# Second key part ahead of the first scores, last row sets on VectorE, output weights rounded on GpSimd

### Which function is being tuned?

```python
hd, rep = 32, 4                                   # 16 heads, 4 key/value heads, window 128, 16 meta keys
x = x + layernorm(attention(layernorm(x)))        # x is (2, 2048, 512) f32
#   q = rope(x @ Wq + bq); k, v = split(x @ Wkv + bkv); k = rope(k)
#   per block of 128 queries: keys = 16 meta keys + the last 128 keys, causal
#   y = softmax(q k^T / sqrt(hd)) v;  y @ Wo + bo
x = x + layernorm(moe(layernorm(x)))              # 8 experts (top 2) and a shared one, 512 -> 128 -> 512, gelu
```

### What does the change do?

It reorders the opening. TensorE issues fewer filling products; it turns set 3 in the middle of the first key part, before that part's last product; and it computes the second key part before the first scores instead of after them. ScalarE empties the whole first query projection, and the first query block's rotation is shared by GpSimd (its cosine product) and VectorE (the rest), out of SBUF instead of PSUM. The pieces of the first load stand in another order. Sets 4 and 5 are normalised on VectorE in chunk 3 instead of on GpSimd in chunk 2. The output weights' high part is rounded on GpSimd instead of on ScalarE.

```diff
@@ -73,9 +73,9 @@
 EMPTIED_AMID = [4, 12]
 
 
-EARLY = [("x_halo", (P, E)), ("x0", (P, E)), ("ident", (P, P)), ("x_meta", (META, E)), ("w_k", (P, KC, P)), ("x1", (P, E)), ("b_col", (P, 2, PARTS)),
-         ("cs0_0", (P, 2, K_COLS[0].stop - K_COLS[0].start)), ("w_q0", (P, KC, P)), ("w_q1", (P, KC, P)), ("mask_0", (P, WINDOW)),
-         ("cs0_1", (P, 2, K_COLS[1].stop - K_COLS[1].start)), ("w_q2", (P, KC, P)), ("w_q3", (P, KC, P)), ("w_v", (P, KC, P)), ("xb", (P, 2, E)),
+EARLY = [("x_halo", (P, E)), ("x0", (P, E)), ("ident", (P, P)), ("x_meta", (META, E)), ("w_k", (P, KC, P)), ("x1", (P, E)), ("w_q0", (P, KC, P)),
+         ("b_col", (P, 2, PARTS)), ("cs0_0", (P, 2, K_COLS[0].stop - K_COLS[0].start)), ("w_q1", (P, KC, P)), ("w_q2", (P, KC, P)), ("mask_0", (P, WINDOW)),
+         ("w_q3", (P, KC, P)), ("cs0_1", (P, 2, K_COLS[1].stop - K_COLS[1].start)), ("w_v", (P, KC, P)), ("xb", (P, 2, E)),
          ("mask_1", (P, TILES - 1, WINDOW)), ("cs1", (P, 2, GROUPS[1].stop - GROUPS[1].start)), ("wo", (P, REP, E)), ("gate", (P, KC, EXPERTS)),
          ("lower", (P, EXPERTS, EXPERTS)), ("b_down", (BOT, UNITS))]
 EARLY_SHAPE = dict(EARLY)
@@ -109,7 +109,7 @@
 
 def turns():
 
-    uses = [(("xT", 0), "t0"), (("xT", 1), "t1"), (("xT", 2), "t2"), (("k", 0), "s0"), (("xT", 3), "s2"),
+    uses = [(("xT", 0), "t0"), (("xT", 1), "t1"), (("xT", 2), "t2"), (("xT", 3), "s2"), (("k", 0), "s0"),
             (("q_first", 0), "y"), (("q", 1), "t0")]
     late = {0: [("k", 1), ("q", 2)],
             1: [("q", 3)],
...
...
...
...
@@ -428,7 +428,9 @@
                 return psum_of(use)
 
             def x_transposes(n):
-                bank = take("xT", n)
+                turn_rows(n, take("xT", n))
+
+            def turn_rows(n, bank):
                 pe.wait_ge(xn_ready[n], 1)
                 rows = rows_of(n)
                 for c in range(KC):
@@ -443,7 +445,7 @@
 
                 return lambda xT, c: tile_pairs(xT, Q_AT[group])[:, c, :, 0:P]
 
-            def projection(use, m, moving, n, newest):
+            def projection(use, m, moving, n, newest, next_rows=None):
 
                 bank = take(*use)
                 rows = bank[:, 0:n] if use[0] not in ("q", "q_first") else bank[:, 0:n].rearrange("p (i n) -> p i n", i=2)
@@ -454,6 +456,8 @@
                 pe.wait_ge(w_lo_ready[m], 1)
                 for c in range(KC):
                     nc.tensor.matmul(rows, w_lo[:, m, c, :], moving(xT_hi, c), start=False, stop=False)
+                if next_rows is not None:
+                    turn_rows(3, next_rows)
                 wait_emptied(pe, ("xT", newest))
                 for c in range(KC):
                     last = nc.tensor.matmul(rows, w_hi[:, m, c, :], moving(xT_lo, c), start=False, stop=(c == KC - 1))
@@ -463,7 +467,8 @@
                 cols = K_COLS[part]
                 if part == 2:
                     pe.wait_ge(meta_copied, 2)
-                projection(("k", part), K_PART, columns(cols), cols.stop - cols.start, K_SETS[part])
+                next_rows = None if part else take("xT", 3)
+                projection(("k", part), K_PART, columns(cols), cols.stop - cols.start, K_SETS[part], next_rows)
 
             def value_rows(group):
                 cols = GROUPS[group]
@@ -578,13 +583,15 @@
             pe.wait_ge(warm_set, 1)
             keep_busy(16)
             pe.wait_ge(ld_eye, 16)
-            for n in range(3):
-                x_transposes(n)
-                keep_busy(2)
+            x_transposes(0)
+            x_transposes(1)
+            keep_busy(2)
+            x_transposes(META_SET)
+            keep_busy(1)
             keys(0)
-            x_transposes(3)
             queries(0)
             queries(1)
+            keys(1)
 
             for c in SLOTS:
                 scores(c)
@@ -597,8 +604,6 @@
                     queries(5)
                 if c in OUT_LOW:
                     out_low(OUT_LOW.index(c))
-                if c == 0:
-                    keys(1)
                 if c < 2:
                     queries(c + 2)
                 if c == 2:
@@ -759,10 +764,6 @@
                 act.wait_ge(ld_w[m], 16)
                 copy(w_hi[:, m, :, :], w_raw[:, m, :, :]).then_inc(w_hi_ready, 1)
 
-            def wo_high(half):
-                act.wait_ge(ld_wo, 16)
-                copy(wo_hi[:, HALVES[half], :], wo_raw[:, HALVES[half], :]).then_inc(wo_hi_ready, 1)
-
             def xT_high(n):
                 wait_full(act, ("xT", n))
                 copy(xT_place(xT_hi, n), xT_in_bank(n)).then_inc(xTh_ready, 1)
@@ -789,10 +790,10 @@
                     act.wait_ge(q_roped, n - 2)
                 nc.scalar.activation(q_rows[:, n % 2, :], psum_of(use)[:, 0:QCOLS], ACT.Identity, bias=b_col[:, 0, m:m + 1]).then_inc(emptied["q"], 1)
 
-            def empty_second_queries():
+            def empty_lead_queries():
                 use = ("q_first", 0)
                 wait_full(act, use)
-                nc.scalar.activation(q_second_rows[:, :], psum_of(use)[:, P:2 * P], ACT.Identity, bias=b_col[:, 0, Q_PART:Q_PART + 1]).then_inc(q_second_moved, 1)
+                nc.scalar.activation(q_lead_rows[:, :], psum_of(use)[:, 0:QCOLS], ACT.Identity, bias=b_col[:, 0, Q_PART:Q_PART + 1]).then_inc(q_lead_moved, 1)
 
             def empty_values(half):
                 blocks = slice(half * BLOCKS // 2, (half + 1) * BLOCKS // 2)
@@ -868,10 +869,11 @@
             w_high(Q_PART)
             xT_high(3)
             w_high(Q_PART + 1)
+            act.wait_ge(ld_bcol, 16)
+            empty_lead_queries()
             w_high(Q_PART + 2)
+            empty_queries(1)
             w_high(Q_PART + 3)
-            act.wait_ge(ld_bcol, 16)
-            empty_queries(1)
             w_high(V_PART)
 
             for c in SLOTS:
@@ -906,10 +908,6 @@
                     widen_inverses(c // REP - 1)
                 if c and c not in EMPTIED_AMID:
                     empty_p(c - 1)
-                if c in (2, 4):
-                    wo_high(c // 4)
-                if c == 1:
-                    empty_second_queries()
                 if c == 13:
                     y_high(2)
                 for e in DOWN_SLOTS.get(c, []):
@@ -1003,7 +1001,9 @@
                 pool.wait_ge(w_hi_ready, SPLIT_ORDER.index(m) + 1)
                 nc.gpsimd.tensor_tensor(w_lo[:, m, :, :], w_raw[:, m, :, :], w_hi[:, m, :, :].bitcast(F32), ALU.subtract).then_inc(w_lo_ready[m], 1)
 
-            def wo_low(half):
+            def wo_parts(half):
+                pool.wait_ge(ld_wo, 16)
+                nc.gpsimd.tensor_copy(wo_hi[:, HALVES[half], :], wo_raw[:, HALVES[half], :]).then_inc(wo_hi_ready, 1)
                 pool.wait_ge(wo_hi_ready, half + 1)
                 nc.gpsimd.tensor_tensor(wo_lo[:, HALVES[half], :], wo_raw[:, HALVES[half], :], wo_hi[:, HALVES[half], :].bitcast(F32), ALU.subtract).then_inc(wo_lo_ready, 1)
 
@@ -1029,15 +1029,17 @@
                     pool.wait_ge(loaded, 16)
                 rope(q_place(n), rows, swap, table[:, 0], table[:, 1], q_swapped, n, q_roped)
 
+            def scale_first_queries():
+                cols = slice(BLOCK_AT[0], BLOCK_AT[0] + P)
+                pool.wait_ge(q_lead_moved, 1)
+                for n in range(2):
+                    if cols.stop > K_COLS[n].start and cols.start < K_COLS[n].stop:
+                        pool.wait_ge(ld_cs0[n], 16)
+                nc.gpsimd.tensor_tensor(qT[:, 0, 0, 0:P], q_lead_rows[:, 0:P], cs[0][:, 0, cols], ALU.mult).then_inc(q_first_scaled, 1)
+
             def rope_second_queries():
                 cols = slice(BLOCK_AT[2], BLOCK_AT[2] + P)
-                pool.wait_ge(q_second_moved, 1)
-                rope(qT[:, 0, 0, P:2 * P], q_second_rows[:, :], q_second_swap[:, :], cs[0][:, 0, cols], cs[0][:, 1, cols], q_second_swapped, 1, q_second_roped)
-
-            def normalise_in(n):
-                pool.wait_ge(rs_in, n + 1)
-                wait_full(pool, ("xT", SET_OF[SET_OF.index(n) - 2]))
-                nc.gpsimd.tensor_scalar(xn_rows(n), x_rows(n), mv_in[:, n, 0:1], rs_in_sb[:, n:n + 1], ALU.subtract, ALU.mult).then_inc(xn_ready[n], 1)
+                rope(qT[:, 0, 0, P:2 * P], q_lead_rows[:, P:2 * P], q_lead_swap[:, P:2 * P], cs[0][:, 0, cols], cs[0][:, 1, cols], q_second_swapped, 1, q_second_roped)
 
             def copy_meta():
 
@@ -1059,10 +1061,11 @@
             rsqrt_in(0)
             rsqrt_in(1)
             rsqrt_in(2)
+            rsqrt_in(3)
             w_low(K_PART)
-            rsqrt_in(3)
             w_low(Q_PART)
             w_low(Q_PART + 1)
+            scale_first_queries()
             w_low(Q_PART + 2)
             rope_queries(1)
 
@@ -1074,17 +1077,14 @@
                 if c == 1:
                     w_low(V_PART)
                 if c == 2:
+                    rsqrt_in(4)
                     rope_second_queries()
-                    rsqrt_in(4)
-                    normalise_in(4)
                     rsqrt_in(5)
-                    normalise_in(5)
```

(51 more changed lines are left out.)

### What did one profiled run look like?

One profiled execution on the slowest core, in us unless ns is written; L12 is line 12 of the kernel. 1 busy time (PEld: TensorE's weight loads), 2 busy tenths in 40 slices (PEclk: granted clock), 3 DMA queues, 4 the chain that ended last, 5 costly groups with the idle time before them and its releaser, 6 DMA issues.

```text
span 149.7 us, 3214 instructions; the slowest of 8 cores (148.3 to 149.7 us)
## 1 busy us (share of the span) xinstructions
PE 138.0 (92%) x1147; PEld 111.6 (75%) x1147; DVE 108.4 (72%) x332; ACT 90.4 (60%) x239; POOL 71.6 (48%) x82
## 2 busy tenths in 40 slices
PE   6988999988999989999997999999999999999960
PEld 4757888855798748876675679999988888787840
DVE  1786789985566686989899679628958254868783
ACT  3077578999675785688969372046685416473321
POOL 0274899999486553900354185410583032360221
PEclk9999999999999999999999999999999999999995
DMA  4899980550000000099600000230005200000034
GB/s 133 187 274 306 336 233 2 200 227 0 4 0 0 0 7 0 2 269 296 278 9 0 0 4 0 70 88 4 2 4 149 61 4 0 0 0 0 0 138 142
DMA packets 5487, 12.84 MB, mean 86 GB/s; under 512 B 1096, under 2 KB 2376, under 8 KB 5088
## 3 DMA queue, kind: packets, MB, share of 16 engines
q1 hardware_dynamic: 5328, 12.32, 26.6%
q0 software_dynamic: 144, 0.33, 0.8%
HBM read 11.58 MB, written 1.06 MB: 84 GB/s over the span
## 4 chain that ended last, share of the span: by engine, by line
PE 73%; DVE 9%; POOL 8%; DMA 3%; ACT 3%; issue 2%; SPq 1%; DVEq 0%; POOLq 0%
PE s_bank L652 12%; PE t_bank L680 11%; PE t_bank L652 6%; PE y_bank L544 5%; PE y_bank L680 4%; PE s_bank L506 4%; PE t_bank L515 4%; DMA x_meta_sb<-early 3%; POOL xn L1040 3%; PE t_bank L453 3%; PE t_bank L519 3%; PE t_bank L459 3%; PE t_bank L456 3%; PE y_bank L554 2%; PE y_bank L563 2%
## 5 line engine op out<-in xcount | busy, mean ns | idle before, releaser
L810 ACT ACTIVATE probs<-s_bank,neg_max 128x208 f32<-128x208 f32 x64 | 27.5, 448 | 8.9 <-DVE neg_max L1238 6.8
L1238 DVE CUSTOM_DVE_ANT_0 s_bank<-s_bank,mask_sb 128x208 f32<-128x208 f32 x64 | 22.4, 403 | 10.3 <-PE s_bank L506 10.1
L1119 POOL TENSOR_TENSOR wu_lo<-wu_raw,wu_hi 128x512 fp32r<-128x512 f32 x8 | 10.7, 1350 | 23.8 <-ACT wu_hi L756 15.3
L810 ACT ACTIVATION_READ_ACCUMULATOR probs<-s_bank,neg_max 128x1 f32 x64 | 14.0, 219 | 0.0
L652 PE MATMUL s_bank<-x2T_hi,wd_hi 128*128 128x256 f32 (+1 forms) x36 | 11.9, 330 | 0.0
L652 PE MATMUL s_bank<-x2T_lo,wd_hi 128*128 128x256 f32 (+1 forms) x36 | 11.5, 319 | 0.0
L652 PE MATMUL s_bank<-x2T_hi,wd_lo 128*128 128x256 f32 (+1 forms) x36 | 11.4, 318 | 0.0
L1229 DVE COPY pT_rest<-t_bank 80x512 f32<-80x512 f32 x16 | 10.8, 675 | 0.7 <-PE t_bank L519 0.7
L515 PEld LDWEIGHTS t_bank<-ident_sb,probs 128*128 128x128 f32 x64 | 6.7, 141 | 5.6 <-issue 5.6
L680 PE MATMUL t_bank<-wu_hi,h_hi 128*128 128x512 f32 x27 | 10.6, 394 | 0.2 <-DVE h_lo L1450 0.2
L1450 DVE TENSOR_TENSOR h_lo<-h_sb,h_hi 128x512 fp32r<-128x512 f32 x8 | 6.0, 756 | 6.7 <-ACT h_hi L756 6.6
(11 more groups left out here) (220 smaller groups left out, 403.6 us busy)
## 6 DMA issues: line engine op xcount, KB each, us to landing
wu_raw<-wu SPq DMA_DIRECT2D x1, 2304.0 KB, 14.6
w_raw<-early SPq DMA_DIRECT2D x6, 256.0 KB, 7.2
wd_raw<-wd SPq DMA_DIRECT2D x1, 1536.0 KB, 7.6
wo_raw_sb<-early SPq DMA_DIRECT2D x1, 1024.0 KB, 11.5
x_all<-early SPq DMA_DIRECT2D x3, 256.0 KB, 3.4
wd_raw<-wd SPq DMA_DIRECT2D x1, 768.0 KB, 6.3
comb_wide<-comb_rows_dram SPq DMA_DIRECT2D x3, 256.0 KB, 4.2
out_rows<-x_all SPq DMA_DIRECT2D x3, 256.0 KB, 2.0
```

The lines of the kernel that those rows point to most:

```text
L810: nc.scalar.activation(probs[:, c % 2, g, :], s_bank[g][:, 0:WINDOW], ACT.Exp, bias=neg_max[:, c % 2, g:g + 1], scale=-1.0, accum_out=row_ ...
L1119: nc.gpsimd.tensor_tensor(wu_lo[:, e % BUFS, :], wu_raw[:, e, :], wu_hi[:, e % BUFS, :].bitcast(F32), ALU.subtract).then_inc(wu_lo_ready, 1)
L1238: nc.vector.tensor_tensor_reduce(out=s_bank[g][:, 0:WINDOW], in0=s_bank[g][:, 0:WINDOW], in1=mask_sb[:, c // REP, :], scale=-SCALE, scalar ...
```

### What were the times without the change?

| | us |
|---|---|
| median of 3 runs | 151.26 (150.85 to 152.03) |
| profiled execution, its own time | 151.5 |
| span of the profiled execution, slowest core | 149.7 (cores 148.3 to 149.7) |
| PE, PEld busy | 138.0, 111.6 |
| DVE, ACT, POOL busy | 108.4, 90.4, 71.6 |

### Faster or slower?

Run time stayed within half a per cent, up by 0.32%.

| | before | changed |
|---|---|---|
| median of 20 runs, us | 151.45 | 152.11 |
| ratio, 95% interval | 1 | 1.0032 (1.0016 to 1.0048) |
| profiled span, slowest core, us | 149.7 | 150.5 |

The account below looks back on a forecast made before the run. It took TensorE as nearly always busy from the first transposes to the fifth chunk, its gaps set by VectorE, ScalarE and GpSimd. Opening zero plus about 0.9 us gained amid the chunks led to 150.4 us, 148.9 to 151.7 in 8 of 10.

Parts of the forecast that it names:

- net of the opening: between 0.3 us gained and 0.5 us lost, say zero: Opening: TensorE's gain at set 3's copy is then waited for at scores(1), so the sum was put at zero.
- About 0.5 us less: Opening, before queries(0): set 3's copy runs under the third key product, cutting a 0.69 us wait by about 0.5 us.
- The second key part delays the first scores: Opening: keys(1), about 1.4 us of TensorE, stands ahead of the first scores, moving their start from 17.30 to near 17.7.
- About 0.9 us gained amid the chunks: Before scores(5): the 1.35 us wait for GpSimd's second row set goes, partly offset by later maxima; sum about 0.9 us.
- Output weights on GpSimd: GpSimd drops 4.2 us of sets, takes two roundings of about 2.1 us each; output-weight work still ends near 39.2.
- The way to the other side: Second key part and set 3's later copy delay first scores over 1 us, carried to chunk 4; GpSimd's roundings slow VectorE; 152.2 us.

### Why was the prediction wrong?

The prediction gave 150.4 us, in a range of 148.9 to 151.7, from a gain of 0.9 us amid the chunks and an opening worth nothing either way. The median was 152.11, above the range and on the other side of the time before.

- **Main cause.** In the changed kernel VectorE takes the statistics of set 3 before it normalises the small meta set, and GpSimd takes set 3's inverse root before the low part of the key weights. Neither the meta set nor the key weights need set 3, but both stand behind it in their engine's fixed list, and the first key part needs both. So the opening hangs on when set 3's rows land, which differs by core. With both orders put back, and all else of the change kept, the kernel took 150.46 us, ratio 0.9933 (0.9911 to 0.9954) to the kernel before; with VectorE's alone back the ratio was 1.0032 (1.0007 to 1.0058), with GpSimd's alone 1.0044 (1.0018 to 1.0071). Either of the two orders is enough to lose the gain.
- **The step that failed: "net of the opening: between 0.3 us gained and 0.5 us lost, say zero".** It measured about 1.4 us lost: the ratio was 1.0032 for the whole change, and 0.9941 for its middle part alone (the old opening, with only sets 4 and 5 moved to VectorE and the rounding of the output weights to GpSimd). The sum for the opening had terms for set 3's copy and for the second key part, and none for a wait behind a load: the starts were read from one core, and what the new order of VectorE and GpSimd puts behind set 3's load was not asked. That left-out term accounts for the miss: with the two orders put back the rest of the new opening did net about nothing, 0.9933 against 0.9941. The kernel before was indifferent to that load: its eight cores reached the scores of chunk 14 within 64.71 to 64.79 us of the first transposes, those of the changed kernel within 63.95 to 66.83.
- **How it grows.** On the two slowest cores of the changed kernel TensorE waited 1.65 and 1.22 us for the meta set, and then its granted clock was 0.5 for the stretch from 12.7 to 16.1 us on one and from 12.6 to 16.0 us on the other. From the meta set to the scores of chunk 14 these cores took 63.65 us, the six others at most 62.67. The slowest core sets the time: in 16 of the 17 executions compared it was one whose mean clock was 0.987 or lower, and over all cores of these executions those at 0.988 or lower had a mean span of 150.07 us, the others 148.81. With three filling products put back the ratio was 1.0008 (0.9978 to 1.0038), and only three of 12 executions had such a core; the nine without one had a median of 151.31 us, 0.85 us above the kernel with both orders put back. So of the 1.4 us about 0.85 may be the lateness itself and the rest the fall of the clock. This is an estimate from a division made after the fact, in a kernel with more filling products. That the idle time made the clock fall is read from their order in the traces; no run set it apart from the lateness. The Trainium skill's page "TensorE: Matmul & The Clock Gate" (Part 1: The HAM clock gate) has the engine's clock go between 1.2 and 2.4 GHz by how busy it has been; by that, the trace agrees in the two levels, 0.5 and 1.0.
- **"About 0.5 us less" for the first queries, from turning set 3 inside the first key part.** The wait for set 3's copy did shrink, from 0.69 to 0.19 us. But from the meta set to the first queries the kernel before took 3.72 us and the changed one, on its core 0, 3.57: 0.15 us. Counted from the first transposes they came 0.38 us sooner on that core and 1.8 us later on the slowest. The second key product started 3.3 us after the statistics of set 3 on all cores, since the low part of the key weights came last.
- **The second key part delays the first scores.** The prediction took 0.5 us off the start of the first scores at 17.30 and put 1.4 us of key part ahead of them, which gives 18.2 and not the 17.7 that it wrote. From the first transposes the scores began 0.94 us later than before on core 0 (9.82 us against 8.88), as 18.2 would have it. But the key part is not what costs it. With that part moved back behind them the kernel was slower, at 1.0123 (1.0085 to 1.0161), and the first scores came as late after the meta set, 8.09 us against 8.10. They wait for the rotation of the first query block, which the prediction left out. Its last step on VectorE used to read PSUM and SBUF and took 0.29 us; now it reads two SBUF tensors beside GpSimd's subtraction of weights and takes 1.26 us. With the key part behind the scores and GpSimd kept off, that step took 0.29 us, TensorE's wait fell from 1.42 to 0.47 us, and the ratio from 1.0123 to 1.0053; the first scores then came 1.0 us sooner than in the changed kernel, but the scores of chunk 14 only about 0.15 us sooner on cores at full clock. So in the changed kernel the key part fills a wait that would be there anyway. The Trainium skill's page "SBUF — State Buffer" (Who interferes with whom) says that a VectorE instruction with two SBUF inputs contends with a GpSimd instruction that reads SBUF, and that the later one waits until the first is done; by that, the trace agrees: on core 0 the addition began at 16.06, GpSimd's subtraction ran from 15.76 to 17.17, and the addition ended at 17.32.
- **About 0.9 us gained amid the chunks.** Right in size: the middle part alone gave 0.9941 (0.9920 to 0.9962), 0.9 us. One of its readings was loose: the rounding that ScalarE loses, said to stand just ahead of the exponentials at 33.34, ran from 27.61 to 28.68, and how much its going brought them forward was not measured apart. The wait of 1.35 us for set 5 is gone, and as predicted the exponentials of the chunk before set the next scores: the last began at 33.06 and ended at 33.51 on core 0, and those scores, begun at 33.41, ran 0.82 us instead of 0.61.
- **Output weights on GpSimd.** The forecast of no harm held, by more than was forecast: a rounding of 1024 columns took 1.04 to 1.23 us in the changed kernel, not 2.1, and the low part was done at 36.56 us on core 0, against 39.22 before.
- **The way to the other side.** It named the second key part and a later copy of set 3, which hold up the first scores by over 1 us, and GpSimd's roundings, which slow VectorE; then 152.2 us. That lies close to the 152.11 measured, but by luck, for the mechanism was another. The first scores did come later after the first transposes, 0.6 us on the best core and 3.5 us on the slowest (9.46 and 12.33 us, against at most 8.88 before), but moving the key part back did not bring them forward, and putting the two orders back won the time. The roundings, kept in the middle part alone, went with a gain.

### What carries over to other kernels?

On engines that run a fixed list, a step that waits for a load holds back all that stands behind it. When a step is moved up, look at what now stands behind its load, on every engine that the step passes through: one list left in the wrong order can undo the cure of the other. Read such an opening on all cores: loads land at other times on each, and the slowest core is the time. If TensorE would wait for another engine's result anyway, work moved into that wait can be nearly free, so price a moved piece of work against that wait before you call it a delay.

### What did the hardware show that was not expected?

- An addition of 128x128 on VectorE with both inputs in SBUF took 1.26 us beside a GpSimd subtraction, and 0.29 us with GpSimd idle; the duration in the trace holds the waiting.
- Where TensorE's clock fell in the changed kernel, it fell after waits of 1.22 and 1.65 us and was at 0.5 until about 16.0 us. A wait of 2.12 us ahead of the first transposes, behind a run of filling products (core 4), and one of 1.02 us (core 1) brought no fall. A wait of 1.06 us for the meta set came before a fall on one core with the key part moved back, and brought none on a core with GpSimd's order alone put back. So the length of a single wait doesn't tell it.
- A rounding of 128x1024 to fp32r on GpSimd took 1.04 to 1.23 us in the changed kernel, hardly longer than one of 128x512 in the last phase of the kernel before, 1.06 us. With the middle part alone the first of the two took 1.91 us on core 0 and the second 1.03; why is open.
